# Stack preparation by pattern copies, residual norms on VectorE, and new instruction orders in a decoder layer

## What was changed

The `rows` stage, its six DMAs, the `blank` stage on GpSimd and `edgesr` on ScalarE go. VectorE clears a pattern of 128x512, two small DMAs put the edges in it, and ScalarE fills each stack with two broadcast copies of 128x2048 (`fill`). The eight residual norms (norm0 to norm3.1) move from ACT_ORDER to DVE_ORDER, where the existing function does one tensor_scalar for each tile; `dev` then leaves out the negated mean and its product. All five orders are changed.

```diff
-    square0 lsr0 edges0 cols0 wq0 x0 wk0 wx0 small0 wo0 rows0 wv0 x1 spread0 spread0.1 spread0.2 spread0.3 x2 rows2
-    wf0 spread1 rows1 ctx2 spread1.2 spread1.1 ctx1 shift0 spread1.3 whole0 x3 ctx0 spread2 spread2.1 res0 spread2.2
+    lsr0 cols0 wq0 edges0 square0 x0 wk0 wv0 x1 small0 wo0 wx0 spread0 spread0.2 spread0.1 spread0.3 x3 x2 res0
+    spread1 whole0 ctx1 spread1.2 spread1.1 shift0 spread1.3 wf0 spread2 spread2.1 ctx0 spread2.3 shift0.1 ctx3 ctx2
...
-    warm22.8 warm21.8 lsr0 warm4.4 bias0 fold0 warm20.8 q0 k0 c0 wx0 q1 k1 S0.2 S0 v0 S0.3 S0.4 v1 turn0 S0.5 S0.1 q2
+    warm20.8 warm22.8 lsr0 warm21.8 fold0 warm4.4 bias0 q0 k0 c0 wx0 q1 k1 S0.2 S0 v0 S0.3 S0.4 v1 turn0 S0.5 S0.1 q2
...
-    edgesr0 xhi0 qhi0 qhi0.1 khi0 khi0.1 xhi1 qhi1 xhi2 khi1 vpad0 vpad1 qhi2 khi2 exp0 vpad2 xhi3 kxc0 exp0.2 exp0.3
+    fill0 xhi0 fill0.1 qhi0 qhi0.1 khi0 khi0.1 xhi1 fill1 fill1.1 qhi1 khi1 xhi2 fill2 vpad0 vpad1 fill2.1 qhi2 exp0
...
-    still0 zero0 lsrc0 folded0 biasc0 weight0.1 qlo0 bvrep0 klo0 qlo0.1 weight0.2 cc0 klo0.1 wxc0 qlo1 max0.2 max0
+    still0 clean0 zero0 lsrc0 folded0 biasc0 weight0.1 qlo0 bvrep0 klo0 qlo0.1 klo0.1 cc0 weight0.2 wxc0 qlo1 max0.2
...
-    blank2 blank0 xlo0 consts0 xlo1 blank1 xlo2 xlo3 resc0 dev0 resc1 xp0 dev0.1 dev1 xp1 resc2 dev1.1 dev2 dev0.2
+    consts0 xlo0 xlo1 xlo2 xlo3 resc0 dev0 resc1 xp0 dev0.1 dev1 xp1 resc2 dev1.1 dev2 resc3 xp2 dev0.2 dev2.1 dev3
...
-                    sp.wait_ge(blanked[n], 1)
+                    sp.wait_ge(prepared[n], 2)
...
-                sp.dma_start(edge_raw[:], edges).then_inc(loaded["loaded_edges"], 16)
+                sp.wait_ge(pattern_blank, 1)
                 for g in range(2):
                     r0 = 64 * g + EDGE_ROW
+                    sp.dma_start(pattern[r0:64 * g + STACK_ROWS:KINDS], edges).then_inc(loaded["loaded_edges"], 16)
...
+            def fill(n, s):
+                act.wait_ge(loaded["loaded_edges"], 32)
+                nc.scalar.copy(stack[n][:, s], pattern[:, s:s + 1].to_broadcast([P, PAIRS, T])).then_inc(prepared[n], 1)
...
+            def clean(n, part):
+                nc.vector.memset(pattern[:], 0.0).then_inc(pattern_blank, 1)
...
-                nc.gpsimd.memset(stack[n][:].bitcast(F32).rearrange("p s j t -> p (s j t)"), 0.0).then_inc(blanked[n], 1)
```

More of the change, by code:

```diff
@@ L33 @@
 SP_ORDER = """
-    square0 lsr0 edges0 cols0 wq0 x0 wk0 wx0 small0 wo0 rows0 wv0 x1 spread0 spread0.1 spread0.2 spread0.3 x2 rows2
-    wf0 spread1 rows1 ctx2 spread1.2 spread1.1 ctx1 shift0 spread1.3 whole0 x3 ctx0 spread2 spread2.1 res0 spread2.2
-    shift0.1 spread2.3 shift1 spread3 spread3.1 shift1.1 spread3.3 res1 spread3.2 ctx3 clear3 shift2 shift2.1 res2
-    shift3 shift3.1 store0 store0.1 res3 store1 store1.1 store2.1 store2 store3 store3.1
+    lsr0 cols0 wq0 edges0 square0 x0 wk0 wv0 x1 small0 wo0 wx0 spread0 spread0.2 spread0.1 spread0.3 x3 x2 res0
@@ L38 @@
+    spread1 whole0 ctx1 spread1.2 spread1.1 shift0 spread1.3 wf0 spread2 spread2.1 ctx0 spread2.3 shift0.1 ctx3 ctx2
+    spread2.2 spread3.1 shift1 spread3 spread3.3 clear3 res1 shift1.1 spread3.2 shift2 shift2.1 shift3 shift3.1 res2
+    res3 store0 store0.1 store1 store1.1 store2.1 store2 store3 store3.1
 """
 PE_ORDER = """
-    warm22.8 warm21.8 lsr0 warm4.4 bias0 fold0 warm20.8 q0 k0 c0 wx0 q1 k1 S0.2 S0 v0 S0.3 S0.4 v1 turn0 S0.5 S0.1 q2
-    k2 T0 S1.3 v2 S1 S1.2 turn0.1 kx0 T0.2 pb0 T0.3 S1.1 k3 S1.4 T0.5 PV0 turn1 T0.4 T0.1 vx0 S1.5 S2.2 PV0.1 S2.1 S2
@@ L42 @@
[L42 to L46, removed]
@@ L47 @@
-    warm3.4
+    warm20.8 warm22.8 lsr0 warm21.8 fold0 warm4.4 bias0 q0 k0 c0 wx0 q1 k1 S0.2 S0 v0 S0.3 S0.4 v1 turn0 S0.5 S0.1 q2
+    k2 T0 S1.3 v2 T0.2 S1 turn0.1 T0.3 k3 S1.2 S1.1 kx0 T0.5 S1.4 PV0 T0.4 T0.1 pb0 S1.5 S2.2 turn1 PV0.1 S2.3 S2 vx0
+    q3 T1.3 z0 v3 turn1.1 S2.5 S2.1 vx1 kx1 S2.4 T1 xt0 T1.2 T1.5 sc0 T1.4 T1.1 turn2 PV1 S3 turn2.1 PV1.1 S3.1 T2.2
+    vx2 g0 S3.3 T2.5 zz0 T2.3 S3.4 z1 S3.5 T2 xx0 S3.2 T2.1 kx2 PV2 turn3 T2.4 xt1 kf0 sc1 T3 T3.2 turn3.1 PV2.1 g1
+    rf0 zz1 vf0 z2 T3.1 T3.3 kx3 xx1 T3.5 T3.4 xt2 vx3 sc2 PV3 PV3.1 kf1 g2 rf1 zz2 vf1 z3 warm27.8 warm5.4 warm8.4
@@ L48 @@
+    warm6.4 xx2 warm9.4 xt3 warm19.4 sc3 kf2 rf2 g3 warm13.4 zz3 vf2 warm2.4 warm16.4 warm10.4 warm11.4 xx3 warm17.4
+    warm24.8 warm18.4 kf3 rf3 vf3 warm25.8 warm26.8 warm15.4 warm23.8 warm0.4 warm12.4 warm3.4 warm7.4 warm1.4
+    warm14.4
 """
 ACT_ORDER = """
-    edgesr0 xhi0 qhi0 qhi0.1 khi0 khi0.1 xhi1 qhi1 xhi2 khi1 vpad0 vpad1 qhi2 khi2 exp0 vpad2 xhi3 kxc0 exp0.2 exp0.3
-    khi3 exp0.5 exp0.4 exp0.1 vxc0 qhi3 exp1.3 vxc1 norm0 xtc0 vpad3 exp1 exp1.2 aexp0 kxc1 exp1.5 anrm0 exp1.4 exp1.1
@@ L52 @@
-    gc0 exp2.2 exp2.3 exp2.5 norm0.1 exp2 norm1 xxc0 kxc2 xtc1 exp2.4 vxc2 exp2.1 relu0 ksq0 aexp1 anrm1 exp3.3 gc1
-    exp3 tanh0 norm1.1 exp3.5 exp3.2 kxc3 xxc1 norm2 exp3.1 xtc2 vxc3 exp3.4 aexp2 anrm2 relu1 gc2 ksq1 tanh1 norm2.1
-    xxc2 norm3 xtc3 aexp3 anrm3 relu2 gc3 tanh2 ksq2 norm3.1 xxc3 relu3 ksq3 tanh3
+    fill0 xhi0 fill0.1 qhi0 qhi0.1 khi0 khi0.1 xhi1 fill1 fill1.1 qhi1 khi1 xhi2 fill2 vpad0 vpad1 fill2.1 qhi2 exp0
+    khi2 xhi3 vpad2 exp0.2 exp0.3 khi3 exp0.5 exp0.4 exp0.1 kxc0 vxc0 qhi3 exp1.3 vpad3 vxc1 kxc1 exp1 xtc0 exp1.2
@@ L55 @@
+    exp1.5 aexp0 exp1.4 anrm0 exp1.1 exp2.2 gc0 vxc2 exp2.5 exp2.3 exp2 xxc0 kxc2 exp2.1 exp2.4 xtc1 relu0 aexp1 anrm1
+    exp3 ksq0 gc1 exp3.2 tanh0 exp3.1 exp3.3 kxc3 xxc1 xtc2 exp3.5 vxc3 exp3.4 aexp2 anrm2 relu1 ksq1 gc2 tanh1 xxc2
+    xtc3 aexp3 relu2 anrm3 ksq2 tanh2 gc3 xxc3 relu3 ksq3 tanh3
 """
 DVE_ORDER = """
-    still0 zero0 lsrc0 folded0 biasc0 weight0.1 qlo0 bvrep0 klo0 qlo0.1 weight0.2 cc0 klo0.1 wxc0 qlo1 max0.2 max0
-    klo1 max0.3 neg0 max0.4 turnc0 max0.5 max0.1 neg0.1 wvf0 qlo2 max1.3 klo2 max1 turnc0.1 max1.2 neg1 pbc0 max1.1
@@ new lines @@
+    max0 klo1 max0.3 neg0 max0.4 turnc0 max0.5 max0.1 neg0.1 qlo2 max1.3 klo2 wvf0 turnc0.1 max1 max1.2 max1.1 klo3
+    max1.4 out0 pbc0 neg1 max1.5 turnc1 max2.2 out0.1 max2.3 max2 neg1.1 qlo3 neg2 res0 turnc1.1 max2.5 norm0 max2.1
+    max2.4 neg2.1 smax0 turnc2 srec0 out1 max3 turnc2.1 max3.1 out1.1 max3.3 ress0 max3.4 norm0.1 max3.5 res1 delta0
+    max3.2 neg3 norm1 turnc3 mixk0 out2 neg3.1 smax1 mixr0 srec1 turnc3.1 out2.1 ress1 gate0 sum0 norm1.1 res2 norm2
+    delta1 stat0 smax2 fin0.1 mixk1 srec2 mixr1 out3.1 fin0 out3 ress2 gate1 sum1 norm2.1 res3 norm3 delta2 mixk2
@@ L64 @@
+    mixr2 smax3 stat1 srec3 fin1.1 fin1 ress3 gate2 sum2 norm3.1 delta3 mixk3 mixr3 stat2 fin2.1 fin2 gate3 sum3 stat3
+    fin3 fin3.1
 """
 POOL_ORDER = """
-    blank2 blank0 xlo0 consts0 xlo1 blank1 xlo2 xlo3 resc0 dev0 resc1 xp0 dev0.1 dev1 xp1 resc2 dev1.1 dev2 dev0.2
-    resc3 xp2 dev2.1 dev3 xp3 dev1.2 dev3.1 dev2.2 dev3.2
+    consts0 xlo0 xlo1 xlo2 xlo3 resc0 dev0 resc1 xp0 dev0.1 dev1 xp1 resc2 dev1.1 dev2 resc3 xp2 dev0.2 dev2.1 dev3
+    dev1.2 xp3 dev3.1 dev2.2 dev3.2
 """
@@ L169, in decoder_layer @@
         stack = [sb(f"stack{r}", [P, 2, PAIRS, T], F32R) for r in range(RING)]
-        edges_at = stack[RING - 1][0:EDGE_ROWS]
         row_max = sb("row_max", [P, 2, 2, PAIRS // 2, NT])
@@ L198, in decoder_layer @@
         sum3 = sb("sum3", [P, NT, C])
-        edge_raw = sum3[0:EDGE_ROWS]
+        pattern = sum3
         x1, x1p, x3 = sum1, sum1, sum3
@@ L271, in decoder_layer @@
         stack_loaded = [[sem(f"stack_loaded{s}_{r}") for r in range(RING)] for s in range(2)]
-        edges_rounded = sem("edges_rounded")
+        pattern_blank = sem("pattern_blank")
         shift_cleared = sem("shift_cleared")
-        blanked = [sem(f"blanked{r}") for r in range(RING)]
+        prepared = [sem(f"prepared{r}") for r in range(RING)]
         shift_loaded = [[sem(f"shift_loaded{r}_{half}") for half in range(2)] for r in range(RING)]
-        rows_loaded = [sem(f"rows_loaded{r}") for r in range(RING)]
         ctx_loaded = [sem(f"ctx_loaded{r}") for r in range(B)]
@@ L365, in spread @@
                 else:
-                    sp.wait_ge(blanked[n], 1)
-                if n == RING - 1:
-                    for r in range(RING):
-                        sp.wait_ge(rows_loaded[r], 16 * 2)
+                    sp.wait_ge(prepared[n], 2)
                 if low:
@@ L386, in load_edges @@
             def load_edges():
-                sp.dma_start(edge_raw[:], edges).then_inc(loaded["loaded_edges"], 16)
-            def edge_rows(n, part):
-                sp.wait_ge(blanked[n], 1)
-                sp.wait_ge(edges_rounded, 2)
+                sp.wait_ge(pattern_blank, 1)
                 for g in range(2):
                     r0 = 64 * g + EDGE_ROW
-                    sp.dma_start(stack[n][r0:64 * g + STACK_ROWS:KINDS].bitcast(F32).rearrange("p s j t -> p (s j t)"),
-                                 edges_at.bitcast(F32).rearrange("p s j t -> p (s j t)")).then_inc(rows_loaded[n], 16)
+                    sp.dma_start(pattern[r0:64 * g + STACK_ROWS:KINDS], edges).then_inc(loaded["loaded_edges"], 16)
             def load_shift(n, half):
```

(14 more changed lines are left out.)

## The program it belongs to

```python
# x (32, 256, 256), ctx (32, 120, 256), float32; 16 heads of 16, rank 32; 8 cross heads for the scale only
x = layernorm(x + attn(x))          # causal softmax(q_lr k_lr^T / sqrt(32)) v, then Wo, bo
x = layernorm(x + xattn(x, ctx))    # softmax over 120, masked after it, out transposed and reshaped, Wp, bp
x = layernorm(x + ffn(x))           # token shift mix; sigmoid(xr Wr) * (relu(xk Wk)^2 Wv)
layernorm(x) = (x - mean) / sqrt(var + 1e-5)
```

## The kernel as it stood

| | |
|---|---|
| time, median of 3 (lowest, highest) | 169.05 us (168.6, 169.28) |
| the profiled execution: time, span of its slowest core | 168.9 us, 167.1 us |
| spans of its cores | 161.5 to 167.1 us |
| mean granted TensorE clock of the cores | 0.928 to 0.968 |
| busy share PE, DVE, ACT, POOL | 92%, 61%, 42%, 25% |

### Profiler output for the unedited kernel

One profiled execution on the slowest core, in us unless ns is written; L12 is line 12 of the kernel. 1 busy time (PEld: TensorE's weight loads), 2 busy tenths in 40 slices (PEclk: granted clock), 3 DMA queues, 4 the chain that ended last, 5 costly groups with the idle time before them and its releaser, 6 DMA issues. The chain is left out here.

```text
span 167.1 us, 3540 instructions; the slowest of 8 cores (161.5 to 167.1 us)
## 1 busy us (share of the span) xinstructions
PE 154.1 (92%) x1304; PEld 119.8 (72%) x1304; DVE 101.4 (61%) x243; ACT 69.8 (42%) x127; POOL 42.4 (25%) x57
## 2 busy tenths in 40 slices
PE   7969999935999999989999999999999987889995
PEld 5749788723876866868676768788678866668774
DVE  4162658912483378990789986828774791366452
ACT  0932324104314270258736547743984054424210
POOL 8854563000050000024100326003423334021001
PEclk9999999995555699999999999999999999999999
DMA  2854877755951000157000010000040000100101
GB/s 67 244 140 113 313 189 176 246 169 163 334 191 64 4 4 4 46 213 226 4 8 4 19 49 4 3 1 6 0 129 0 0 0 0 65 4 2 63 4 63
DMA packets 11657, 13.92 MB, mean 83 GB/s; under 512 B 2223, under 2 KB 8495, under 8 KB 11605
## 3 DMA queue, kind: packets, MB, share of 16 engines
q1 hardware_dynamic: 11639, 13.69, 26.6%
HBM read 5.69 MB, written 1.05 MB: 40 GB/s over the span
## 5 line engine op out<-in xcount | busy, mean ns | idle before, releaser
L1027 DVE TENSOR_REDUCE row_max<-ps_wide 128x4 f32<-128x1024 f32 (+1 forms) x24 | 28.7, 1217 | 12.9 <-PE ps_wide L601 12.9
L588 PE MATMUL ps_wide<-stack 64*128 64x128 f32 (+1 forms) x256 | 29.6, 334 | 5.0 <-DMA stack<-shift_turned 4.9
L588 PEld LDWEIGHTS ps_wide<-stack 64*128 64x128 f32 x256 | 20.2, 208 | 13.2 <-issue 9.8
L806 ACT ACTIVATE p<-ps_wide 128x1024 f32<-128x1024 f32 x24 | 24.2, 1027 | 10.0 <-PE ps_wide L601 9.8
L1207 POOL TENSOR_TENSOR rstd<-var,neg_half 128x2 f32<-128x2 f32 x12 | 8.5, 705 | 75.2 <-DVE var L1084 75.2
L740 PE MATMUL ps_m<-idle 128*128 128x256 bf16 x144 | 20.6, 301 | 3.3 <-DVE bq_fold L977 1.6
L740 PEld LDWEIGHTS ps_m<-idle 128*128 128x128 bf16 x144 | 14.7, 106 | 7.6 <-DVE bq_fold L977 1.9
L897 POOL TENSOR_TENSOR xT_lo<-x_in,xT_hi 128x512 fp32r<-128x512 f32 x4 | 5.5, 1382 | 26.8 <-ACT xT_hi L762 26.8
L641 PE MATMUL ps_o<-p,v_pad 128*32 128x256 f32 (+1 forms) x256 | 12.1, 329 | 0.0
L1176 POOL MEMSET stack<- 128x4096 f32 x3 | 10.5, 3513 | 0.3 <-POOLq L1283 0.3
L870 ACT ACTIVATE x<-sum,neg_mr,rstd 128x256 f32<-128x256 f32 x8 | 4.4, 593 | 13.4 <-POOL neg_mr L1213 13.4
(11 more groups left out here) (140 smaller groups left out, 298.8 us busy)
## 6 DMA issues: line engine op xcount, KB each, us to landing
stack<-parts SPq DMA_DIRECT2D x24, 256.0 KB, 2.9
x_in<-in_x_turned SPq DMA_DIRECT2D x4, 256.0 KB, 5.5
x_res<-in_x SPq DMA_DIRECT2D x4, 256.0 KB, 2.8
out_x<-sum SPq DMA_DIRECT2D x8, 128.0 KB, 1.8
p<-in_weights SPq DMA_DIRECT2D x3, 256.0 KB, 6.0
w_whole<-in_weights SPq DMA_DIRECT2D x1, 768.0 KB, 9.6
p<-in_weights SPq DMA_DIRECT2D x1, 512.0 KB, 6.9
w_whole<-in_weights SPq DMA_DIRECT2D x1, 512.0 KB, 5.8
```

The costliest lines, as they stand in the source:

```text
L588: nc.tensor.matmul(target[:, at_h:at_h + width], stack[slot_of(n)][r0:r0 + STACK_ROWS, left, h // 2, rows_at:rows_at + P], stack[slot_of(n ...
L806: nc.scalar.activation(p[:, c, :], wide_of("T", n, c)[:], ACT.Exp).then_inc(exp_done[c], 1)
L1027: nc.vector.tensor_reduce(row_max[:, half, :, j0:j0 + nj, tile], wide_of("S", n, c)[:].rearrange("p (g j w) -> p g j w", j=nj, g=2), AX_X, ...
```

## Timing with the edit

Faster: a run takes 6.6% less time than it did.

The changed kernel takes 159.46 us, the median of 4 executions (157.43 to 160.75); the kernel before, timed beside it, 169.03 us (168.60 to 169.28). The ratio is 0.934, 95% interval 0.919 to 0.949; it leaves out the two executions after the change that lie more than 1.5% above its fastest (160.34 and 160.75 us), and by the medians of all four it would be 0.943. The profiled execution is the longest of the four, 160.75 us, so its rows are read for where time lies within a core, and its spans are not set against the median.

A forecast was written before the change was run, and what follows sets the result against it. TensorE bounds the kernel from start-up to the last sequence, then a chain of short steps over all engines; 0.8 + 1.6 - 1 + 1 + 4 - 0.5 = 6 us saved, plus a little for clock: 162.5 us, 157 to 167.5.

The forecast's parts named there:

- the wait: At the first T, 4.87 us for its shift DMA: fewer DMAs ahead should shorten it, counted as 1 us saved.
- the clock: At the first T it falls to half speed for four to five slices; no change of this was counted.
- the norms: Residual norms moved to VectorE, right after rstd: 1.4 us each, three in the last sequence and a half, 4 us saved.
- about half a microsecond for the slowest core: Whole kernel: beyond the 6 us sum, "a little" was allowed for the slowest core's clock.
- the way in which the time would end slower: Fills or reordered loads delay the first shift DMA, TensorE stays at half clock four more slices: 8 us back, 171 us; slower 0.09.
- VectorE's added work: Norms on VectorE, 8 x 0.73 = 5.8 us at 61% busy, were to cost some 0.5 us.
- The terms up to the first S: Start-up: 0.8 us from an earlier first x, 1.6 us from the last k half's low part, minus 1 us for fills.
- Fills of 1.85 us each: Six ScalarE fills, mostly lying in waits; those of stacks 1 and 2 may cost about 1 us.
- The low part of the last k half: Start-up on VectorE: made at 19.46 behind the split of Wv though ready at 17.87; put first, 1.6 us saved.

## Afterwards

### Why the prediction was right on the whole and wrong in two of its terms

The forecast was 162.5 us, 157 to 167.5, faster; 159.46 us was measured, a gain of 9.6 us where 6.5 were forecast. Direction and range held. The terms held less well: the wait and the clock gave more than was forecast and the norms less, so the errors partly cancelled, and that is luck.

**Main cause.** The stacks' new preparation, broadcast copies in place of GpSimd clearings and six row DMAs, gave most of the gain. With the new preparation alone in the kernel before, TensorE's wait at the first T (4.7 to 5.5 us on the eight cores before) was gone, the first output projection came at 58.07 us and not at 64.42 (medians of the cores; 58.46 with the whole change), and the time was 164.80 us, beside 169.18 for the kernel before. With the old preparation put back alone into the changed kernel, TensorE waited 2.05 to 5.39 us at the first T on all cores again, the first output projection came at 64.92 us, and the time was 168.87 us. That time holds more than the wait: 3.8 of the 6.5 us came ahead of the first S, where TensorE waited 1.16 to 2.60 us for a load that was issued behind the row copies, and in the profiled execution the clock was 0.81 on six cores near the end.

**The step that failed: the wait at the first T and the clock.** The prediction gave 1 us for a shorter wait and no change of clock, on the ground that similar weight loads still stood ahead of the shift DMA. The weight load was not what held it: with the 768 KB of feed-forward weights issued early in the changed kernel again, the time stayed at 157.48 us. On no core did TensorE then wait more than 0.53 us at the first T. With the whole change the stretch from first S to first T fell by 3.9 us (15.83 to 11.89, medians of the cores). The issue queue shows where. In the kernel before (core 6), then in the changed one (core 2), the rows are the end of the first shift on VectorE, the three spread DMAs ahead of the shift's DMAs, and these; the line with three figures gives the shortest, median and longest issue (ns) of a spread DMA between 20 and 36 us.

```profile
30.70 0.27 DVE L1047 COPY shift_turned<-ps_m 32x128 f32<-32x128 f32 x1
...
30.11 5.46 SPq L375 DMA_DIRECT2D stack<-parts  x3
...
36.32 1.43 SPq L402 DMA_DIRECT2D stack<-shift_turned  x2
...
L375 SPq DMA_DIRECT2D stack<-parts x6: 529/1073/3168, 20.0 to 34.3; - x6
```

```profile
29.71 0.27 DVE L1038 COPY shift_turned<-ps_m 32x128 f32<-32x128 f32 x1
...
24.14 1.84 SPq L371 DMA_DIRECT2D stack<-parts  x3
...
30.00 1.44 SPq L394 DMA_DIRECT2D stack<-shift_turned  x2
...
L371 SPq DMA_DIRECT2D stack<-parts x8: 536/578/783, 21.1 to 34.0; - x8
```

Before, the shift was ready on VectorE at 30.97 us, but SyncE was still held in the issue of a spread DMA (up to 3.17 us for one) and reached the shift at 36.32; on the eight cores the shift lay ready for 5.34 to 6.05 us. After, no spread DMA's issue in these rows took more than 0.78 us, and on all cores the shift went out 0.03 us after VectorE had written it, at 29.98 us on core 2. The long issues go with the row copies of 80 KB, each of five rows, ahead of them, but not with them alone: without any row copy and with the 768 KB load early, the longest issue of a spread DMA ahead of the first shift was still 1.52 us in one run and 1.71 in another, and the shift went out at once. With the old preparation put back alone, a weight load behind the row copies took 3.39 us to issue on one core, and the shift went out 5.2 us after it was ready (1.9 to 5.4 us on the eight cores). The clearing of the second stack released nothing: in the kernel before it ended at 23.79 us, and the spread DMA that needs it was issued at 24.87, behind the issue of a load that ended at 24.77. No run took the row copies away and left the clearings, so the copies' part, against that of the clearings, is read from this queue and not shown by a run of its own. On how such a copy is spread, the Trainium skill, DMA: Bandwidth & Descriptors, section Why a DMA increments its semaphore by 16 and not by 1, states that the number of DMA engines must divide the outermost dimension of both sides; an estimate by that is five of the 16 engines for these copies, and no row here shows the count.

**The clock.** The wait cost more than its own length. Before, on the slowest core, the granted clock fell to 0.5 (1.2 GHz, the lower of its two levels) during the 4.87 us stop and stayed there for 20.5 us (36.8 to 57.3), and the first eight matmuls of T took 1.12 us; after the change they took 0.66 us. From the first T to the first output projection the median core gained 2.5 us (25.46 to 22.96). Apart from about half a microsecond for the slowest core, the prediction had named the clock only as the way in which the time would end slower. The Trainium skill, TensorE: Matmul & The Clock Gate, section What's actually happening, says that activity releases a throttle and that there are two rates; the trace agrees: eight equal matmuls took 1.15 us on a core that had not stopped and 2.06 us on one that had just stood still for 1.92 us. One run shows a third value: with the old preparation put back alone, six cores had a granted clock of 0.81 from about 142 us to the end. With the stop of 1.92 us removed, by halving the feed-forward weight Wvf later on VectorE, all cores held clock 1.00 from 30 to 60 us, but the time, 158.38 us, did not fall measurably. Not all of the wait was won: in the changed kernel six cores ran at 0.5 for 3.4 to 6.8 us from about 24 us on, behind idle time ahead of the first S, and took 11.9 to 13.4 us from first S to first T, where the other two took 10.6.

**The norms: mechanism right, size too large.** The forecast was 1.4 us for each of three norms, 4 us, less 0.5 us for VectorE's added work; the two durations it starts from, 2.24 us on ScalarE and 0.73 on VectorE, give 1.5 and not 1.4. The stretch from the first output projection to the last feed-forward matmul, the same on all cores, fell by 2.11 us (92.37 to 90.26). With the norms back on ScalarE in places as before, it took 92.11 us and the kernel 161.13 us: 1.85 us are the norms, beside 3.5 forecast. The mis-sized step is that the norm would run right after rstd. VectorE still had the gate and the sum of the previous sequence ahead of it, and the last norm on the chain started 0.65 us after rstd; from the variance to the end of the norm it takes 2.32 us (141.60 to 143.92), against 3.18 us before (148.86 to 152.04, from the row below, of core 6, to the end of ScalarE's norm in the earlier trace rows): 0.86 us a norm.

```profile
148.86 0.17 DVE L1084 TENSOR_SCALAR var<-mv 128x2 f32<-128x2 f32 x1
```

From the last output projection to the last feed-forward stage, where two norms lie and not three, the gain is 1.67 us (21.95 to 20.28). With the norms back on ScalarE this piece took 21.39 us on seven cores, so 1.1 us of it is the norms and the rest the new orders. No run sets a price on VectorE's added work by itself.

**Start-up: right size, in part by luck.** The terms up to the first S were 0.8 + 1.6 - 1 = 1.4 us; the medians are 23.12 and 22.14, 1.0 us. Fills of 1.85 us each were estimated, and 1.90 us measured; the 1 us that they were to cost can't be separated. The low part of the last k half came 4.3 us earlier (15.20, not 19.46), more than forecast. On the two slowest cores 1.2 us of that is the earlier start of the first q (11.30, not 12.47), 1.4 us its new place on VectorE, and 1.7 us came from TensorE's speed, which the forecast did not have: the first q and k took 3.12 us (11.30 to 14.42) with matmuls of 0.28 us, and 4.83 us before (12.47 to 17.30) with most of them at 0.41. Little of it reached the first S. Before, S followed the matmuls of the next sequence's k without idle time on all cores, 0.8 to 1.2 us after the last spread DMA that it needs had landed. After, on seven cores, TensorE idles 1.1 to 1.4 us and S starts 0.1 us after that landing.

By the medians of the cores the first output projection comes 6.0 us earlier and the last stretch is 2.1 us shorter, 8.1 us together; the spans of the slowest cores in the two profiled executions differ by 8.1 us as well (167.1 and 159.0). The gain of 9.6 us in the time is larger, as the profiled execution after the change was the longest of its four. What stays open: the share of the row copies against that of the clearings, and what makes single cores fall to half clock in executions without a trace.

### To carry to other kernels

When an engine waits for a small DMA, look at when its data were ready and when it was issued: here 5.35 us lay between the two, behind other DMAs of the same queue, and copies of a few long rows had made those slow to issue. A stop of TensorE is priced with the half clock that follows it, and a change that removes the stop gains both. When an operation moves to another engine, price its start by what stands ahead of it in that engine's order: the eight norms were worth 1.85 us between two good places, and one of them behind an exponential cost some 9 us more.

### What the runs showed of the hardware

The issue of one 256 KB spread DMA took 0.53 to 3.17 us on SyncE on the slowest core of the kernel before, and ahead of the first shift at most 0.65 us on any core once the five-row copies were gone; with the 768 KB load ahead of it and no such copies, up to 1.71 us. A TensorE stop of 1.92 us was followed by half clock: eight matmuls took 2.06 us and not 1.15. Not every stop was: on core 3 of the changed kernel 1.16 us ahead of the first S was followed by full clock. A ScalarE copy of 128x2048 took 1.90 us, about as long as each of the two copies of 5x2048 before, 3.70 us together: 5 partitions or 128 made almost no difference.
